# Causal self-attention of 16 heads: the all-zero block handled through value sums

### What does this kernel compute?

```python
def _L0_attn_ref(x, Wq, Wk, Wv, Wo):
    q = (x @ Wq).reshape(B, T, H, Dh)
    k = (x @ Wk).reshape(B, T, H, Dh)
    v = (x @ Wv).reshape(B, T, H, Dh)
    scores = jnp.einsum('bthd,bshd->bhts', q, k)
    mask = jnp.tril(jnp.ones((T, T), dtype=scores.dtype))
    scores = scores * mask
    attn = jax.nn.softmax(scores / T ** 0.5, axis=-1)
    out = jnp.einsum('bhts,bshd->bthd', attn, v).reshape(B, T, H * Dh)
    return out @ Wo
```

### What was edited?

The probabilities of query tile 0 on key tile 1 are no longer transposed, copied or multiplied by the values. GpSimd copies one column of that block for each head into `e0`. TensorE makes the column sums of the second value tile once (`v_sums`), VectorE spreads them over a block-diagonal `vrest`, and for each four heads the columns are transposed (`rest_turn`), copied by ScalarE (`rest_kept`) and multiplied by `vrest` into the same PSUM bank (`rest_add`). The seven added semaphores are left out here.

```diff
...
@@ -297,7 +304,10 @@
         mask = buf("mask", [P, QT, TOK], fp32)
         sm = buf("sm", [P, 2, QT, TOK], fp32)
         pr = buf("pr", [P, PR, QT, TOK], fp32)
-        prT = buf("prT", [P, 2, QT, TOK], fp32)
+        prT = buf("prT", [P, 2, 3 * P], fp32)
+        vrest = xn[0:SD, 0, :].rearrange("p (m h d) -> p m h d", m=CT, h=HPT)
+        e0 = xn[:, 1, 0:P].rearrange("p (m h) -> p m h", m=CT)
+        e0T = xn[0:SD, 1, P:3 * P].rearrange("p (a q) -> p a q", a=2)
         nmax = buf("nmax", [P, SH, QT], fp32)
         den = buf("den", [P, SH, QT], fp32)
         rden = buf("rden", [P, SH, QT], fp32)
@@ -594,12 +604,22 @@
             pool.affine_select(out=mask[:, :, :], in_=mask[:, :, :], compare_op=ALU.is_ge, fill=0.0, base=0,
                                pattern=[[P, QT], [-1, TOK]], channel_multiplier=1).then_inc(s.mask_done, 1)
             ln_pool(1)
+            pool.wait_ge(s.ln_T, 2 * QT)
+            pool.memset(e0, 0.0).then_inc(s.rest_zero, 1)
+            pool.memset(vrest, 0.0).then_inc(s.rest_zero, 1)
+            pool.wait_ge(s.rest_zero, 2)
+            pool.affine_select(out=vrest, in_=vrest, compare_op=ALU.not_equal, fill=1.0,
+                               base=0, pattern=[[0, CT], [-1, HPT], [0, SD]], channel_multiplier=1
+                               ).then_inc(s.rest_zero, 1)
             for h in range(SH):
 
                 pool.wait_ge(s.a_rden, h + 1)
                 pool.tensor_tensor(out=pr[:, h % PR, :, :], in0=pr[:, h % PR, :, :],
                                    in1=rden[:, h, :].unsqueeze(2).to_broadcast([P, QT, TOK]),
                                    op=ALU.mult).then_inc(s.a_norm, 1)
+                pool.wait_ge(s.a_norm, h + 1)
+                pool.tensor_copy(e0[:, h // HPT, h % HPT:h % HPT + 1], pr[:, h % PR, 0, TOK - 1:TOK]
+                                 ).then_inc(s.rest_in, 1)
             pool.wait_ge(s.an_kept, CT)
             pool.memset(h16[:, :, :, :, HID:HPAD], 0.0).then_inc(s.h_pad, 1)
             ln_pool(2)
@@ -758,6 +778,7 @@
                 act.wait_ge(s.a_masked, h + 1)
                 if h >= PR:
                     act.wait_ge(s.a_T, h - PR + 1)
+                    act.wait_ge(s.rest_in, h - PR + 1)
                 for t in range(QT):
                     act_.activation(pr[:, h % PR, t, :], sm[:, a, t, :], ACT.Exp,
                                     bias=nmax[:, h, t:t + 1], accum_out=den[:, h, t:t + 1]
@@ -768,14 +789,23 @@
                 act.wait_ge(s.a_T, h + 1)
                 if h >= 2:
                     act.wait_ge(s.ao_psum, h - 1)
-                act_.activation(prT[:, a, :, :], bank[2 + a][:, :].rearrange("p (t q) -> p t q", t=QT), ACT.Copy
-                                ).then_inc(s.a_Tkept, 1)
+                act_.activation(prT[:, a, :], bank[2 + a][:, 0:3 * P], ACT.Copy).then_inc(s.a_Tkept, 1)
+
+            def rest_kept(m):
+                act.wait_ge(s.rest_T, m + 1)
+                if m >= 2:
+                    act.wait_ge(s.rest_done, m - 1)
+                act_.activation(e0T[:, m % 2, :], bank[3][0:SD, 0:P], ACT.Copy
+                                ).then_inc(s.rest_kept, 1)
 
             for h in range(SH + T_LAG):
                 if h >= T_LAG:
                     pT_kept(h - T_LAG)
+                if h > T_LAG and (h - T_LAG - 1) % HPT == HPT - 1:
+                    rest_kept((h - T_LAG - 1) // HPT)
                 if h < SH:
                     a_exps(h)
+            rest_kept(CT - 1)
 
             act.wait_ge(s.gate_in, 16)
             act_.activation(gate16[:, 0, :, :], gate_sb[:, :, :], ACT.Copy, scale=WS).then_inc(s.gate_hi, 1)
@@ -1080,9 +1110,14 @@
             for t in range(QT):
                 dve.wait_ge(s.qk_psum, 2 * QT + t + 1)
                 vec.tensor_copy(av[:, t, :], bank[4 + t][:, :]).then_inc(s.v_kept, 1)
+            dve.wait_ge(s.v_sum, 1)
+            dve.wait_ge(s.rest_zero, 3)
+            vec.tensor_tensor(vrest, bank[6][0:SD, :].rearrange("p (m h d) -> p m h d", m=CT, h=HPT),
+                              vrest, ALU.mult).then_inc(s.v_rest, 1)
+
             def a_kept(m):
 
-                dve.wait_ge(s.ao_psum, (m + 1) * HPT)
+                dve.wait_ge(s.rest_done, m + 1)
                 vec.tensor_copy(anT[:, m, :], bank[4 + m][:, 0:TOK]
                                 ).then_inc(s.an_kept, 1)
 
@@ -1403,10 +1438,11 @@
                 pe.wait_ge(s.a_norm, h + 1)
                 if h >= 2:
                     pe.wait_ge(s.a_Tkept, h - 1)
-                for k in range(QT):
-                    for t in range(QT):
-                        last = nc.tensor.transpose(bank[2 + h % 2][:, k * TOK + t * P:k * TOK + (t + 1) * P],
-                                                   pr[:, h % PR, t, k * P:(k + 1) * P], ident[:, :])
+                if h > HPT and h % HPT == 1:
+                    pe.wait_ge(s.rest_kept, h // HPT)
+                for b, (t, k) in enumerate(((0, 0), (1, 0), (1, 1))):
+                    last = nc.tensor.transpose(bank[2 + h % 2][:, b * P:(b + 1) * P],
+                                               pr[:, h % PR, t, k * P:(k + 1) * P], ident[:, :])
                 last.then_inc(s.a_T, 1)
 
             def a_out(h):
@@ -1414,11 +1450,30 @@
                 if h == 0:
                     pe.wait_ge(s.v_kept, 2)
                 m, r = h // HPT, SD * (h % HPT)
-                for k in range(QT):
-                    last = mm(bank[4 + m][r:r + SD, 0:TOK],
-                              av[:, k, h * SD:(h + 1) * SD], prT[:, h % 2, k, :], start=k == 0, stop=k == QT - 1)
-
-                last.then_inc(s.ao_psum, 1)
+                if m == 2:
+                    pe.wait_ge(s.v_rest, 1)
+                mm(bank[4 + m][r:r + SD, 0:TOK], av[:, 0, h * SD:(h + 1) * SD], prT[:, h % 2, 0:TOK],
+                   start=True, stop=False)
+                mm(bank[4 + m][r:r + SD, P:TOK], av[:, 1, h * SD:(h + 1) * SD], prT[:, h % 2, TOK:3 * P],
+                   start=False, stop=False).then_inc(s.ao_psum, 1)
+
+            def v_sums():
+                pe.wait_ge(s.v_kept, 2)
+                mm(bank[6][0:SD, :], ones[:, 0:SD], av[:, 1, :], start=True, stop=True).then_inc(s.v_sum, 1)
+
+            def rest_turn(m):
+                pe.wait_ge(s.rest_in, (m + 1) * HPT)
+                if m >= 2:
+                    pe.wait_ge(s.rest_kept, m - 1)
+                nc.tensor.transpose(bank[3][0:SD, 0:P], e0[:, m, :], ident[:, :]
+                                    ).then_inc(s.rest_T, 1)
+
+            def rest_add(m):
+                pe.wait_ge(s.rest_kept, m + 1)
+                if m == 0:
+                    pe.wait_ge(s.v_rest, 1)
+                mm(bank[4 + m][:, 0:P], vrest[:, m, :, :].rearrange("p h d -> p (h d)"), e0T[:, m % 2, :],
+                   start=False, stop=True).then_inc(s.rest_done, 1)
 
             values(0)
             a_scores(0)
@@ -1427,10 +1482,17 @@
             for h in range(2, SH + T_LAG + 1):
                 if h < SH:
                     a_scores(h)
+                if h == 3:
+                    v_sums()
                 if 0 <= h - T_LAG < SH:
                     a_transpose(h - T_LAG)
                 if 0 <= h - T_LAG - 1:
                     a_out(h - T_LAG - 1)
+                    if h - T_LAG > HPT and (h - T_LAG - 1) % HPT == 0:
+                        rest_add((h - T_LAG - 1) // HPT - 1)
+                    if (h - T_LAG - 1) % HPT == HPT - 1:
+                        rest_turn((h - T_LAG - 1) // HPT)
+            rest_add(CT - 1)
             pe.wait_ge(s.watt3_in, 16)
             for t in range(QT):
                 for k in range(CT):
```

More of the change, by code:

```diff
@@ L166, in __init__ @@
         self.an_kept = sem("an_kept")
+        self.v_sum = sem("v_sum")
+        self.v_rest = sem("v_rest")
+        self.rest_zero = sem("rest_zero")
+        self.rest_in = sem("rest_in")
+        self.rest_T = sem("rest_T")
+        self.rest_kept = sem("rest_kept")
+        self.rest_done = sem("rest_done")
         self.ay_psum = sem("ay_psum")
```

### What did one profiled run look like?

One profiled execution on the slowest core, in us unless ns is written; L12 is line 12 of the kernel. 1 busy time (PEld: TensorE's weight loads), 2 busy tenths in 40 slices (PEclk: granted clock), 3 DMA queues, 4 the chain that ended last, 5 costly groups with the idle time before them and its releaser, 6 DMA issues.

```text
span 1023.5 us, 21307 instructions
## 1 busy us (share of the span) xinstructions
PE 983.7 (96%) x7948; PEld 719.3 (70%) x7948; DVE 771.6 (75%) x1068; ACT 772.3 (75%) x1381; POOL 427.7 (42%) x300
## 2 busy tenths in 40 slices
PE   6896999999999999999999999999998999989997
PEld 3554677877787878787777777778787665555553
DVE  4776888888888787888888888888788366556664
ACT  3775999898998898899888898989895234624552
POOL 1674555555554555555555555555450002400000
PEclk9998999999999999999999999999999999999999
DMA  8121100000000000000000000000036420019782
GB/s 307 42 83 42 43 2 2 1 1 0 0 0 0 0 0 0 0 0 0 0 0 0 0 0 0 0 1 1 2 133 218 157 71 1 1 19 280 213 232 52
DMA packets 39724, 48.72 MB, mean 48 GB/s; under 512 B 17472, under 2 KB 27712, under 8 KB 39168
## 3 DMA queue, kind: packets, MB, share of 16 engines
q1 hardware_dynamic: 39680, 48.13, 14.8%
HBM read 43.66 MB, written 0.52 MB: 43 GB/s over the span
## 4 chain that ended last, share of the span: by engine, by line
PE 84%; DVE 5%; ACT 3%; POOL 3%; issue 3%; DMA 1%; SPq 0%; POOLq 0%; DVEq 0%; ACTq 0%
PE bank L1309 10%; PE bank L1312 10%; PE bank L1311 10%; PE bank L1160 7%; PE bank L1162 7%; PE bank L1161 7%; PE bank L1279 5%; PE bank L1281 5%; PE bank L1280 5%; PE bank L1219 3%; PE bank L1196 2%; PE bank L1260 2%; PE bank L1418 2%; PE bank L1377 1%; PE bank L1475 1%
## 5 line engine op out<-in xcount | busy, mean ns | idle before, releaser
L1309 PE MATMUL bank<-ctx_hi,p 128*128 128x257 f16 x1024 | 281.7, 275 | 0.9 <-DVE tn L979 0.5
L1312 PE MATMUL bank<-ctx_hi,p 128*128 128x257 f16 x1024 | 279.4, 273 | 0.0
L1311 PE MATMUL bank<-ctx_lo,p 128*128 128x256 f16 x1024 | 277.9, 271 | 0.0
L571 POOL TENSOR_TENSOR r_key<-norm,half_neg 128x4 f32<-128x4 f32 x128 | 222.7, 1740 | 102.4 <-DVE norm L943 100.1
L563 POOL TENSOR_TENSOR ksq<-ksq 128x512 f16<-128x512 f32 x128 | 165.1, 1290 | 232.0 <-ACT ksq L667 232.0
L702 ACT ACTIVATE scores<-bank,r_key 128x256 f32<-128x256 f32 x512 | 201.0, 487 | 0.0
L934 DVE SCALAR_TENSOR_TENSOR k<-bank,k 128x512 f16<-128x512 f32 x128 | 88.3, 690 | 116.5 <-ACT k L678 114.8
L967 DVE TENSOR_TENSOR p<-scores,p 128x1024 f16<-128x1024 f32 x128 | 155.8, 1217 | 3.0 <-ACT p L688 2.9
L959 DVE TENSOR_TENSOR scores<-scores,maxrow 128x1024 f32<-128x1024 f32 x128 | 157.3, 1229 | 0.6
L714 ACT ACTIVATE scores<-scores 128x1024 f32<-128x1024 f32 x128 | 138.0, 1078 | 11.9 <-DVE scores L959 11.7
L1279 PE MATMUL bank<-q,k 128*128 (+1 forms) x512 | 140.2, 274 | 0.5 <-ACT scores L702 0.5
(11 more groups left out here) (167 smaller groups left out, 1557.5 us busy)
## 6 DMA issues: line engine op xcount, KB each, us to landing
gu_raw<-in_L_ffn_w_gate_dram SPq DMA_DIRECT2D x8, 704.0 KB, 5.2
gu_raw<-in_L_ffn_w_up_dram SPq DMA_DIRECT2D x8, 704.0 KB, 6.3
stage<-in_L_xattn_Wq_dram SPq DMA_DIRECT2D x4, 1024.0 KB, 5.9
stage<-in_ctx_dram SPq DMA_DIRECT2D x4, 1024.0 KB, 12.1
wo_x<-in_L_xattn_Wo_dram SPq DMA_DIRECT2D x1, 4096.0 KB, 15.2
wd_raw<-in_L_ffn_w_down_dram SPq DMA_DIRECT2D x8, 512.0 KB, 7.0
stage<-in_L_xattn_Wk_dram SPq DMA_DIRECT2D x2, 1024.0 KB, 7.3
stage<-in_L_xattn_Wv_dram SPq DMA_DIRECT2D x2, 1024.0 KB, 5.4
```

Source lines behind the costliest of these rows:

```text
L571: pool.tensor_tensor(out=r_key[:, a, :], in0=norm[:, a, :], in1=half_neg[:, 0:PER], op=ALU.pow).then_inc(s.r_ready, 1)
L1309: mm(dst[:, 0:CD + 1], p16[:, a, 0, kt, cols], ctx_hi[:, tile, 0:CD + 1], start=j == 0 and kt == 0, stop=False)
L1311: mm(dst[:, 0:CD], p16[:, a, 0, kt, cols], ctx_lo[:, tile, :], start=False, stop=False)
L1312: last = mm(dst[:, 0:CD + 1], p16[:, a, 1, kt, cols], ctx_hi[:, tile, 0:CD + 1], start=False, stop=j == NCH - 1 and kt == PER - 1)
```

### How long did it take before?

| | value |
|---|---|
| time, median of 3 runs | 1025.54 us (1024.04 to 1026.3) |
| the profiled execution | 1025.21 us, its span 1023.5 us |
| TensorE matmul / load busy | 983.7 us (96%) / 719.3 us (70%) |
| VectorE, ScalarE, GpSimd busy | 771.6, 772.3, 427.7 us |
| self-attention's loop over heads | about 858 to 894 us of the span |
| granted TensorE clock there | 1.00 |
| ScalarE in it, a copy of transposed probabilities (L771) | 593 ns, x16 |
| ScalarE in it, an exponential (L762), two a head | 500 ns, and 187 ns to read its sum |
| VectorE in it, masking and maximum (L1068, L1070) | 689 and 686 ns |

### Did it help?

The kernel now needs 2.2% more time.

| | before | changed |
|---|---|---|
| median | 1025.34 us (1024.04 to 1026.3, 6 runs) | 1050.33 us (1043.44 to 1053.24, 6 runs) |
| profiled execution, its span | 1025.21, 1023.5 us | 1043.44, 1041.7 us |
| mean granted clock of TensorE | 0.992 | 0.973 in the profile, 0.964 to 0.968 in the other five |
| values(0) begins, output projection begins | 849.90, 894.06: 44.16 us | 847.71, 912.31: 64.60 us |
| from there to the end of the span | 129.4 us | 129.4 us |

The change made the kernel slower: ratio 1.0215, 95% interval 1.0186 to 1.0245 (the two medians alone give 1.0244). The profiled execution lost 20.4 us in the self-attention, reached it 2.2 us earlier, and lost nothing behind it.

What follows compares the result with a forecast made beforehand. The prediction took TensorE alone to bound the loop over heads; its terms, -6.4 + 1.5 + 1.65 + 0.65 + 0.4 = -2.2 us, gave 1023.3 us, range 1021.3 to 1025.2.

Steps and rivals of the forecast that it cites:

- The failed step: In the fill, masking of head 2 waits on VectorE for value sums and their multiplication, starting 1.65 us later.
- 0.41 us saved a head: In the loop over heads, TensorE's period falls from 2.32 to 1.91 us, 6.4 us over 15 to 16 heads.
- The strongest way to the other side: Four turn, copy, add round trips uncovered by neighbouring heads, 0.8 us lost each, about 1026.5 us; no chance of its own.
- TensorE bounds the loop, with a period of 1.91 us: In the loop over heads, TensorE alone sets the pace; value products fall to 0.71 us, the period to 1.91.
- Added work of 1.5 us: On TensorE, four small transposes and products, 0.15 + 0.22 us each, add 1.5 us in all.
- ScalarE, GpSimd and VectorE stay below: In the loop: ScalarE about 1.65 us a head, GpSimd 1.04 plus a one-column copy, VectorE about 1.55, below TensorE's period.
- The drain, 0.4 us late: In the drain, the last normalisation, now behind column copies, comes perhaps 0.4 us late.
- The end: Before the output projection, TensorE turns the last column block, waits for ScalarE's copy and adds it: 0.65 us idle.
- The sum at full clock: Over the whole kernel, loop saving, added work, fill, end and drain sum to -2.2 us.

### Why was the prediction wrong?

The prediction was 1023.3 us, 2.2 below before; measured were 1050.33 against 1025.34 us.

**The main cause is TensorE's clock.** The change put a multiplication on VectorE, which waits for sums from TensorE, ahead of the masking of head 2; TensorE then waited 1.6 us for that masking's maximum where it had waited 0.7. Some 2.5 us after that wait had ended, at 862.4 us of the span, the granted clock fell from 1.00 (2.4 GHz) to 0.50 (1.2 GHz) and stayed there for 48 us, into the drain of the loop over heads. The Trainium skill (TensorE: Matmul & The Clock Gate, Part 1) knows these two levels alone for this gate; the trace agrees, since the stretches between the fall and the return read 0.50. At half clock a head took 3.64 us; at full clock the same head takes 2.00. The stage took 64.60 us; the same kernel with TensorE kept at work through the wait took 43.64. The difference, 21 us, is the clock's, and the change itself is worth -0.5 us.

**Shown by runs.** Moving only that multiplication three heads further on, behind the masking of head 4, gave 1026.02 us with a mean clock of 0.989 or more in ten of ten executions (ratio to before 0.9974, 0.995 to 0.9998). Leaving it in place and filling the wait with two unused products gave 1027.49 us, mean clock 0.987 or more. Adding the sums and the multiplication to the kernel before made its clock fall too, but in its trace for 14 us only, at a median of 1035.2 us. So the loss has two parts: a standstill that drops the clock, and a loop that doesn't win it back. The changed kernel was not measured again on the chip of these three. That its fall hangs on the chip is unlikely: on this same chip the kernel before with sums and multiplication lost the clock in its trace, and so did one with the lighter loop alone (below).

**The failed step**: in the fill, the masking of head 2 "starts 1.65 us later", and that was all this wait was taken to cost. It was read as a delay alone and added to a sum in which every term (0.41 us saved a head, 1.5 us of added work) was a row at full clock. The delay was sized well: head 1's transposes came 13.31 - 11.51 = 1.80 us later. What the wait did to TensorE's clock was not asked, and it cost 21 us. The strongest way to the other side was taken to be uncovered round trips of the four-head shares, 0.8 us each and 1026.5 us in all; the chain shows only short waits for them (0.4 us in the drain and 0.4 at the end), and the way that came about wasn't named.

**The lighter loop has its own share.** With three blocks a head and nothing of the zero block's share (value sums, column copies and additions left out), the waits in the fill were 0.8 and 0.4 us, almost as before the change, and the clock fell in three of four executions (1041.71 to 1043.56 us; the fourth took 1023.41). Once down, it stayed down in the traces of the changed loop and of that one until the scores had ended. Putting the fourth transpose back did not help: mean clock 0.963 to 0.967 in four of four, 1055.02 us. The Trainium skill (TensorE: Matmul & The Clock Gate, Part 4) says that a transpose does not count as TensorE's activity for the clock in the way that other matmuls do; these four executions are in line with that, without proving it. One more product of 128 columns a head, so that the value products stream as many columns as before, seems to have helped in some: of seven executions three had a mean clock of 0.965 to 0.969, three 0.984 to 0.988 and one 0.995. It is also more work than the transpose, so whether the columns or the amount of work matter, and what else does, isn't shown.

**TensorE bounds the loop, with a period of 1.91 us**: right in kind, 2.00 measured at full clock. Three transposes took 0.48 and not 0.44 us, the two 256-column passes 0.55 and not 0.49; only the two 128-column passes were as forecast (0.22). The forecast divided each group of the old loop by its count (0.58 by four transposes, 0.98 by four passes). The differences give an estimate of the true price: one transpose fewer saved 0.58 - 0.48 = 0.10 us and not 0.146, so a part of each group's time stays however short it is. The missing 0.09 us a head is 1.4 us over the 15 to 16 heads of the forecast.

**Added work of 1.5 us**, from four transposes of 0.15 and four products of 0.22: it came to 1.8 us at full clock, but otherwise split. The transposes took 0.21 to 0.23 us each. The first two products cost next to nothing: the head with the first took 2.01 us where others took 2.00, because the product ran beside the scores of the next head (they started at 872.90 and 872.91). The last two found no scores beside them and took 0.41 and 0.48 us.

**ScalarE, GpSimd and VectorE stay below**: right. The one-column copy took 185 ns, the shorter copy of transposed probabilities 489 instead of 593 ns, and at full clock TensorE waited for none of them in the loop itself.

**The drain, 0.4 us late**: right in size by luck. The forecast was a late last normalisation. At full clock TensorE did wait 0.4 us there, but for ScalarE's copy of the turned columns of heads 8 to 11, so it is one of the uncovered round trips that the forecast counted only in its rival.

**The end**: the last copy and its handovers left 0.34 us idle, where 0.65 was forecast, and the turn and the addition took 0.23 and 0.48 us around it, where they were taken at 0.15 and 0.22. The whole, 1.05 us against 1.02, came out right because these two misses cancel.

**The sum at full clock** was -2.2 us forecast and -0.5 measured; with the multiplication moved it was -2.3 (a stage of 41.84 us), the forecast's number by another way, without its 1.65 us in the fill.

Open: the trace is of the shortest execution, 1043.44 us. The other five, 1047.93 to 1053.24 us with mean clocks of 0.964 to 0.968, were longer at the low clock; where, no trace shows.

### What carries over to other kernels?

Ask of every new wait of TensorE not only how late it makes the work but whether the clock survives it, and look at the granted clock first when a time comes out far from the sum. Work whose result is needed only much later should not stand ahead of work that TensorE is waiting for: three heads further on the multiplication made nothing late, and the stage took 41.84 us and not 64.60. Work taken from TensorE in a loop can make it easier to lose the clock and harder to get it back, so a kernel with less work can be a slower one.

### What did the runs show of the hardware that was not expected?

- A wait of 1.6 us, in a stretch of 4 us in which TensorE worked 2.0, was followed by half the clock; waits of 0.7 and 0.4 us in the old loop were not. Waits of 0.8 and 0.4 us ahead of a loop with three transposes and narrower products were, by mean clock in three of four executions.
- TensorE at half clock was busy in all but short gaps for 48 us and stayed at 0.50; the old loop came back after 14 us.
- The outcome near the edge differs between executions of one kernel: 1023.41 or 1041.71 to 1043.56 us with three blocks alone, and anything from 1026.66 to 1055.32 us with one more product a head.
